# Look-ups and one-hots spread over eight steps, and all counts per bin on ScalarE while the left half of the columns is sorted

## The diff under test

All 48 counts go to ScalarE. VectorE packs the keys at once, sorts the left 512 columns by themselves (nine levels), then takes the counts, packs the fillers and sorts the right 512 columns; the tenth level goes over all 1024. The deviations of `x` are taken in the second merge instead of the first, the table rows start one merge later, and the turn of a table row is issued one row ahead of its product. In the windows each of the eight steps has one `spread`, one `onehots_t` and one `look_up`: the last four of super-block k + 1 in the first four steps, the first four of k + 2 in the last four. One-hots for the sums are made four tiles at a time, two steps ahead, and released by additions rather than by sums. Core of the diff:

```diff
-    CUTS_ACT = CUTS // 2
+    CUTS_ACT = CUTS
...
             normalise(0, 0)
+            normalise(1, 1)
...
-                    normalise(b + 1, 1 - u)
+                    normalise(b + 2, u)
...
-            def one_hot(batch, w):
-
-                for t in range(BATCH):
-                    act.activation(onehot[:, w, t, :], iota_1[:, :], ACT.Abs, scale=-1.0, bias=slot_s[:, ds(batch * BATCH + t, 1)]).then_inc(s_near, 1)
...
+            def one_hot(step, q):
+
+                half = onehot[:, q // 2 % 2, q % 2 * PER:(q % 2 + 1) * PER, :]
+                for t in range(PER):
+                    act.activation(half[:, t, :], iota_1[:, :], ACT.Abs, scale=-1.0, bias=slot_s[:, ds(step * PER + t, 1)]).then_inc(s_near, 1)
...
-                    if q % 2 == 0:
-                        if q or gathered is not None:
-                            act.wait_ge(s_sum, k * T + q * PER)
-                        one_hot(k * (STEPS // 2) + q // 2 + 1, (q // 2 + 1) % 2)
-                    if q < 4:
-                        onehots_t(n, 2 * q)
-                        onehots_t(n, 2 * q + 1)
-                    if q == 4:
+                    if q < STEPS // 2:
+                        onehots_t(n, q + STEPS // 2)
+                    elif q == STEPS // 2:
+                        if gathered is not None:
+                            copy_ids(n + 1, u)
                         copy_looked_up(n)
-                weights(n, 1 - u)
+                    if q >= STEPS // 2 and gathered is not None:
+                        onehots_t(n + 1, q - STEPS // 2)
+                    if q == STEPS - 1:
+                        weights(n, 1 - u)
+                    act.wait_ge(s_add, k * T + (q + 1) * PER)
+                    one_hot(k * STEPS + q + 2, (q + 2) % STEPS)
...
+            def turn_rows(b, u):
+                pe.wait_ge(s_xh, b + 1)
+                for k in range(KD):
+                    last = pe.transpose(ps[:, 4 + u, k * P:(k + 1) * P], xh[:, u, k * P:(k + 1) * P], ident[:, :])
+                last.then_inc(s_xhp, 1)
...
-                turn_ids(n)
-                for q in range(4):
-                    sum_step(k, u, q, (0, PER // 2))
-                    if q:
-                        look_up(n, 2 * q - 1)
-                    spread(n, 1 - u, 2 * q)
-                    sum_step(k, u, q, (PER // 2, PER))
-                    look_up(n, 2 * q)
-                    spread(n, 1 - u, 2 * q + 1)
-                turn_hr(n, 1 - u, gathered)
...
+                for q in range(STEPS):
+                    if q == half:
+                        turn_hr(n, 1 - u, gathered)
...
                     sum_step(k, u, q, (0, PER // 2))
+                    if q < half:
+                        look_up(n, half + q - 1)
+                        spread(n, 1 - u, half + q)
+                    elif q == half:
+                        look_up(n, STEPS - 1)
+                        if more:
+                            turn_ids(n + 1)
+                    elif more:
+                        look_up(n + 1, q - half - 1)
+                        spread(n + 1, u, q - half)
                     sum_step(k, u, q, (PER // 2, PER))
...
-            for k in range(CUTS_ACT, CUTS):
-                dve.wait_ge(s_dve, own.value)
-                own.add(dve.tensor_scalar(key_b[:, 0:DUMMY_AT], src_i[:, 0:DUMMY_AT], float((k + 1) * P), 0.0, ALU.is_ge, ALU.add,
-                                          accum_out=at_least[:, 1 + k:2 + k]))
...
             pack_keys(0, DUMMY_AT)
+            sort_half(0)
...
+            sort_half(1)
+            now, then = (key_a, key_b) if LOG_SN * (LOG_SN - 1) // 2 % 2 == 0 else (key_b, key_a)
+            now, then = row_stages(LOG_SN, now, then)
...
-                if q == 1:
+                if q == 2:
                     inverse_std_x()
```

More of the change, by code:

```diff
@@ L324, in gat_moe_block @@
         end_at, start_at, carry_at = P, 2 * P, 3 * P
-        ids_at = 3 * P
         factor_at = 2 * P
@@ L503, in copy_ids @@
                 act.wait_ge(s_ids, n + 1)
-                act.activation(ids_t[:, u, :], ps[:, 1, ids_at:ids_at + P // 2].bitcast(BF16), ACT.Copy, scale=STEEP).then_inc(s_idst, 1)
+                act.activation(ids_t[:, u, :], ps[:, SPREAD, 0:P // 2].bitcast(BF16), ACT.Copy, scale=STEEP).then_inc(s_idst, 1)
             def onehots_t(n, j, at_start=False):
@@ L515, in onehots_t @@
                 act.activation(half, half, ACT.Relu, scale=-1.0, bias=ones[:, 0:1]).then_inc(s_oht, 1)
-            def one_hot(batch, w):
-                for t in range(BATCH):
-                    act.activation(onehot[:, w, t, :], iota_1[:, :], ACT.Abs, scale=-1.0, bias=slot_s[:, ds(batch * BATCH + t, 1)]).then_inc(s_near, 1)
[L521 to L524, removed]
+            def one_hot(step, q):
+                half = onehot[:, q // 2 % 2, q % 2 * PER:(q % 2 + 1) * PER, :]
+                for t in range(PER):
+                    act.activation(half[:, t, :], iota_1[:, :], ACT.Abs, scale=-1.0, bias=slot_s[:, ds(step * PER + t, 1)]).then_inc(s_near, 1)
+                act.wait_ge(s_near, (step + 1) * PER)
+                half = half.rearrange("p t n -> p (t n)")
+                act.activation(half, half, ACT.Relu, scale=-1.0, bias=ones[:, 0:1]).then_inc(s_onehot, 1)
             def copy_looked_up(n, at_start=False):
@@ L545, in _ @@
                 act.wait_ge(s_hst[u], 16 * (BINS // 2))
-            one_hot(0, 0)
             copy_ids(0, 0)
@@ L550, in _, with window @@
             copy_looked_up(0, at_start=True)
+            copy_ids(1, 1)
+            for q in range(2):
+                one_hot(q, q)
+            for j in range(STEPS // 2):
+                onehots_t(1, j)
             weights(0, 0)
-            def window(k, u, gathered):
+            def window(k, u, gathered=None):
                 n = k + 1
@@ L559, in window @@
                         place_targets(n + 1, u)
-                    if q == 0:
-                        copy_ids(n, 1 - u)
-                    if q % 2 == 0:
-                        if q or gathered is not None:
-                            act.wait_ge(s_sum, k * T + q * PER)
-                        one_hot(k * (STEPS // 2) + q // 2 + 1, (q // 2 + 1) % 2)
-                    if q < 4:
-                        onehots_t(n, 2 * q)
-                        onehots_t(n, 2 * q + 1)
-                    if q == 4:
-                        copy_looked_up(n)
-                weights(n, 1 - u)
+                    if q < STEPS // 2:
[3 more added lines that the diff above has]
+                            copy_ids(n + 1, u)
+                        copy_looked_up(n)
+                    if q >= STEPS // 2 and gathered is not None:
[4 more added lines that the diff above has]
+                    one_hot(k * STEPS + q + 2, (q + 2) % STEPS)
             with act.Fori(0, BLOCKS // 2 - 1) as i:
@@ L575, in _ @@
                     window(i * 2 + u, u, i + 1)
[L576 to L581, removed]
+            window(BLOCKS - 2, 0)
+            for q in range(STEPS - 2):
+                act.wait_ge(s_add, (BLOCKS - 1) * T + (q + 1) * PER)
+                one_hot((BLOCKS - 1) * STEPS + q + 2, q + 2)
+            act.wait_ge(s_add, TILES + 2 * PER)
             act.memzero(x_sb[:, NB - 1:XB, :]).then_inc(s_passed, 1)
@@ L643, in table_rows @@
                         b = i * 2 + u
[L644 to L647, removed]
+                        turn_rows(b + 1, 1 - u)
                         pe.wait_ge(s_xht, b + 1)
@@ L666, in _, with turn_ids @@
                 n = turn_keys(sort_buffer(q, 0), n, 0, (0, 1))
-                if q == 1:
[L668 to L671, removed]
-                n = turn_keys(sort_buffer(q, 1), n, 2, (1, 0))
-                ahead = min(done + 3, BINS // 2) if q < LOG_P else BINS // 2
-                table_rows(done, ahead)
-                done = ahead
+                if q >= 3:
+                    ahead = done + (1 if q < 5 else 2)
+                    table_rows(done, ahead)
+                    done = ahead
+                n = turn_keys(sort_buffer(q, 1), n, 2, (1, 0))
+                if q >= 2:
+                    if q == 2:
+                        pe.wait_ge(s_wx, 1)
+                        turn_rows(0, 0)
+                    ahead = min(done + 3, BINS // 2) if q < LOG_P else BINS // 2
+                    table_rows(done, ahead)
+                    done = ahead
             turn_keys(sort_buffer(LOG_P + 1, 0), n, 0, (0, 1))
             PE_ = mybir.EngineType.PE
-            def turn_ids(n):
-                pe.transpose(ps[:, 1, ids_at:ids_at + P // 2].bitcast(BF16), slot_b16[:, ds(n * T, T), :].rearrange("p t h -> p (t h)"),
+            def turn_ids(n, at_start=False):
+                if not at_start:
+                    pe.wait_ge(s_abs, n * STEPS)
+                pe.transpose(ps[:, SPREAD, 0:P // 2].bitcast(BF16), slot_b16[:, ds(n * T, T), :].rearrange("p t h -> p (t h)"),
                              ident_b[:, :]).then_inc(s_ids, 1)
```

(75 more changed lines are left out.)

## The computation

```python
h = (layernorm(x) @ W).reshape(N, H, F)
h_l = (a_l * h).sum(-1); h_r = (a_r * h).sum(-1)
e = leaky_relu(h_l[row] + h_r[col], 0.2)
ex = jnp.exp(e - segment_max(e, row)[row])
att = ex / segment_sum(ex, row)[row]
out = segment_sum(att[:, :, None] * h[col], row)      # row = src, col = dst
```

## Where the time went without the edit

| | before |
|---|---|
| median of three runs | 1886.0 us (1881.87 to 1889.13) |
| profiled execution, own time | 1884.43 us |
| its span | 1882.3 us |
| mean granted TensorE clock | 0.837 of full speed |
| busy TensorE / VectorE / ScalarE / GpSimd | 68% / 68% / 52% / 43% of the span |
| gathers (line 426) | 832, mean 959 ns, 798.2 us in all |
| sums on TensorE (line 739) | 1664 passes (two a tile), 595.0 us |
| additions on VectorE (line 1124) | 832, 350.9 us |
| weighing on VectorE (line 1108) | 208, 251.4 us |
| one-hots on ScalarE (lines 520 and 524) | 253.4 and 137.1 us |

### Profiler output for the unedited kernel

The page is one execution under the profiler, slowest core; times in us unless marked ns, Lnnn a source line. Parts: engine busy times, 40 slices in busy tenths (PEclk is TensorE's granted clock), DMA queues, the critical chain, the costliest instruction groups (busy, mean ns, idle before and its releaser), DMA issues.

```text
span 1882.3 us, 26074 instructions
## 1 busy us (share of the span) xinstructions
PE 1283.7 (68%) x5456; PEld 860.9 (46%) x5457; DVE 1276.0 (68%) x2924; ACT 977.6 (52%) x2313; POOL 812.4 (43%) x858
## 2 busy tenths in 40 slices
PE   0037653467676777777676776776774679999997
PEld 0024432244444544445444454454542246676675
DVE  8998896456777766667777676667778635545545
ACT  7733336356656666666656666666654422222222
POOL 0000006777777777777777777767730000000000
PEclk9997776678878788787788788778778789999999
DMA  5001102333333333333333333333464010000000
GB/s 170 0 17 37 43 34 72 107 106 108 106 107 103 100 102 102 102 99 99 102 102 100 103 100 102 103 97 102 94 51 137 0 51 23 22 11 22 11 22 25
DMA packets 71396, 140.96 MB, mean 75 GB/s; under 512 B 17032, under 2 KB 43974, under 8 KB 71366
## 3 DMA queue, kind: packets, MB, share of 16 engines
q0 software_dynamic: 39936, 110.81, 23.2%
q1 hardware_dynamic: 31430, 29.82, 4.8%
HBM read 127.51 MB, written 13.06 MB: 75 GB/s over the span
## 4 chain that ended last, share of the span: by engine, by line
issue 36%; PE 22%; DVE 19%; ACT 16%; POOL 3%; DVEq 2%; ACTq 1%; DMA 0%; POOLq 0%
PE ps L739 10%; ACT arena_b L520 5%; DVE arena_a L1124 5%; ACT arena_b L513 4%; PE ps L702 4%; PE ps L651 4%; ACT arena_b L515 3%; DVE arena_a L949 3%; PE ps L692 3%; POOL rows_x L426 3%; DVE arena_a L950 3%; ACT arena_b L524 2%; DVE rows_x L1108 2%; DVE arena_a L910 1%; PE ps L659 1%
## 5 line engine op out<-in xcount | busy, mean ns | idle before, releaser
L426 POOL DMA_INDIRECT rows_x<-h_table,idx x832 | 798.2, 959 | 582.8 <-issue 527.8
L739 PE MATMUL ps<-rows_x,arena_b 128*128 128x260 f32 x1664 | 595.0, 499 | 69.7 <-DVE rows_x L1108 50.5
L1124 DVE TENSOR_TENSOR arena_a<-arena_a,ps 128x260 f32 x832 | 350.9, 422 | 290.7 <-PE ps L739 221.9
L739 PEld LDWEIGHTS ps<-rows_x,arena_b 128*128 128x128 f32 x1664 | 368.5, 245 | 157.6 <-issue 63.2
L1108 DVE TENSOR_TENSOR rows_x<-rows_x,ps 128x1024 f32<-128x1024 f32 x208 | 251.4, 1219 | 12.1 <-ACT rows_x L535 0.7
L520 ACT ACTIVATE arena_b<-iota,slot_s 128x128 f32<-128x128 f32 x832 | 253.4, 387 | 11.1 <-PE ps L739 11.1
L513 ACT ACTIVATE arena_b<-ps,minus_n 128x512 bf16<-128x512 f32 x208 | 142.3, 684 | 174.5 <-PE ps L692 174.4
L441 POOL TENSOR_TENSOR r<-ve,half_col 128x4 f32<-128x4 f32 (+1 forms) x13 | 12.7, 977 | 479.4 <-DVE ve L1311 479.4
L702 PE MATMUL ps<-hl_parts,arena_b 128*128 x832 | 115.6, 184 | 133.6 <-ACT arena_b L515 132.8
L619 ACT ACTIVATE arena_a<-ps,b_sb 128x512 f32<-128x512 f32 (+1 forms) x104 | 68.9, 663 | 256.4 <-PE ps L827 256.1
L702 PEld LDWEIGHTS ps<-hl_parts,arena_b 128*128 128x128 bf16 x832 | 82.3, 99 | 243.2 <-issue 226.6
(11 more groups left out here) (249 smaller groups left out, 1335.9 us busy)
## 6 DMA issues: line engine op xcount, KB each, us to landing
rows_x<-h_table,idx POOLq DMA_INDIRECT x832
h_table<-arena_b SPq DMA_DIRECT2D x50, 130.0 KB, 1.9
rows_x<-in_x_dram SPq DMA_DIRECT2D x1, 6144.0 KB
out_dram<-arena_b SPq DMA_DIRECT2D x12, 512.0 KB, 2.8
rows_x<-in_x_dram SPq DMA_DIRECT2D x1, 4096.0 KB, 14.8
rows_x<-in_x_dram SPq DMA_DIRECT2D x1, 2048.0 KB
arena_b<-in_L_ffn_W_dram SPq DMA_DIRECT2D x4, 512.0 KB, 4.7
arena_a<-in_src_dram SPq DMA_DIRECT2D x1, 390.5 KB, 3.1
```

The source lines that it names most:

```text
L426: pool.indirect_dma_start(out=rows[:, u, t, :], out_offset=None, in_=h_table, in_offset=bass.IndirectOffsetOnAxis(ap=idx[:, u, t:t + 1], a ...
L739: pe.matmul(ps[:, 4 + t % 4, 0:HW], onehot[:, q // 2 % 2, t % BATCH, :], rows[:, u, t, :], start=True, stop=True).then_inc(s_sum, 1)
L1124: dve.tensor_tensor(where, where, ps[:, 4 + t % 4, 0:HW], ALU.add).then_inc(s_add, 1)
```

## On the chip

The kernel now needs 2.8% less time.

The changed kernel took 1834.09 us (median of four runs, 1832.74 to 1834.88); the kernel before, beside it, 1887.57 us. The ratio is 0.972, 95% interval 0.9695 to 0.9744. The profiled execution spans 1832.1 us, 50.2 us less than the 1882.3 us of before. TensorE's mean granted clock is 0.848 of full speed (0.837 before). In eight windows, before (first line) and after, it is 0.80 and 0.81, nearly the same. The columns are the stretch, its length, the busy time of TensorE, its weight loads, VectorE, ScalarE and GpSimd with their instructions, the granted clock, the share of the DMA engines and GB/s.

What follows compares the result with a forecast made beforehand. The windows were taken as held up by sums coming late from crowded look-ups, with GpSimd's gathers close behind. From 1886 us, 38 us for windows and net 10 us for the sort came off: 1838 us, range 1812 to 1868.

Steps and rivals of the forecast that it cites:

- a floor of 39.5 to 40 us: In the windows: GpSimd, gathering almost without a break, can go no faster than about 39.5 to 40 us a window.
- The gather that waits: In the windows: the third gather of a window's four groups waits for late sums.
- about 33 us of work a window: In the windows: VectorE's work, given that it waited 8.9 us a window for sums.
- The term of the windows: Window loop: spreading the look-ups gives 40.6 us a window, 1.6 us less, in 24 windows: 38 us.
- The sum for the windows: Window loop: 38 us saved in total over 24 windows.
- The row sort: Sort before the merges: ends about 10 us earlier, with VectorE's own counts, 23.2 us, off the path.
- A half stage: Row sort: a stage over half the columns takes an estimated 0.79 us, against 1.33 us for a full stage.
- The counts were to be ready: Row sort: ScalarE's 48 counts end near 52 us, just when the products of the weights, near 50, are done.
- The merges: After the row sort: second merge may stall about 4 us for ScalarE's squares; earlier table-row turns give back about as much.
- The rival: Windows: late-step look-ups delay sums, TensorE at half clock, 0.6 us more a window, 1900 us; slower by over 0.5%: chance 0.07.

## Review

### Why the prediction held, and where its terms were off

**The main cause.** The kernel became faster, 1887.57 to 1834.09 us, because the look-ups no longer crowd the first half of a window. With the new sort, spread look-ups and the one-hots in batches as before, the windows took 40.2 us and the kernel 1834.74 us; with the new sort, the new one-hots and crowded look-ups, 42.0 us and 1877.41 us. Between the traces of before and after, the windows' pace fell from 42.1 to 40.2 us, 44.6 us in 23 windows. The sort brought another 14.4 us, and the window before last took back 7.3 us.

**That the gathers had a floor of 39.5 to 40 us, just below the pace of before: right, a little low.** It was worked out as the pace, 42.2 us, less the 2.7 us a window that GpSimd waited for sums. Of these, 0.30 us in each of the 30 waits is the gap that stands before every gather; without it the wait is 2.0 us and the floor 40.1 us, against the 40.0 us of 32 gathers 1.25 us apart. With a quarter of the gathers left out, the windows of before stayed at 42.1 us, so there the other engines set the pace; those of the changed kernel fell from 40.2 to 36.1 us, so here the gathers do. The spread took about 6 us from the loop over TensorE, VectorE and ScalarE (42.1 to 36.1 us), though a part of that may be the clock's, which was 0.80 in the one run and 0.87 in the other. Only 2 us of it could be had, because GpSimd gathers 32 times 1.25 us. The share of busy time would not have told this: GpSimd is called busy 44% of the span, and 76% of eight windows in which it issues one gather after the other.

Two readings on the way were off, and the sum does not hang on them. The gather that waits was said to be the third of a window's four groups; it is the second, which starts when 16 of the 32 tiles are summed, at the end of the four crowded steps. VectorE was said to hold about 33 us of work a window; it was busy 29.4 us.

In those windows the DMA engines are busy 0.42 of the time while GpSimd issues without a break but for 0.30 us a gather. The Trainium skill, page "Perfetto Trace Analysis", section on what "DMA-bound" means, lists the issuing engine's track, solid with DMA slices, as a limit apart from the DMA engines; the trace agrees, with 0.95 of every 1.25 us in gathers.

**The term of the windows, 1.6 us each in 24: under-sized, and one window was missed.** The pace fell by 1.9 us, almost to the floor of 40.0 us, since the other engines need clearly less than that. But the window that prepares the last super-block grew from 41.5 to 48.9 us. The sum for the windows, 38 us, came out close (44.6 less 7.3) only because the two errors cancel, and that was luck.

**The row sort, that it ends 10 us earlier: right.** The first merge started at 105.13 us in place of 114.63 us, 9.5 us earlier. A half stage was put at 0.79 us and took 0.79 us. The counts were to be ready just when VectorE had done the products of the weights; it waited 3.0 us for them.

The Trainium skill, page "VectorE: DVE Perf Modes", section "The TRN2 errata", gives (N + 151) / 0.96 ns for one fp32 tensor-tensor add, 691 ns at 512 elements; by the same formula 256 elements take 424 ns, an estimate. The trace agrees for the minima and maxima of the sort, with 0.69 and 0.42 us. Two operations of half the length thus cost 0.15 us more than one of the full length; a stage has a minimum and a maximum, and two half stages cost 1.59 us where one full stage costs 1.33 us.

**The merges, a stall of 4 us for the squares and as much back: wrong.** There was no stall. When VectorE came to the deviations in the second merge at 126.2 us, ScalarE was already done with the squares and waited 2.9 us for VectorE; before the change it had waited 14.8 us, and that slack took in the 22 us of later counts together with the move by one merge. The merges, from the first scaled key to the first gather, took 172.6 us in place of 177.7 us, so that the first gather came 14.6 us earlier where 10 us were expected. How these 5.1 us come about stays open: with the rows turned only just before their product, the first gather came 1.6 us later, no more than it differs between traces of kernels that have the same code up to there (277.69 to 279.60 us), and the merges still took only 174.1 us. In the chain of waits over the merges the products of the table rows were the largest part before, 37.4%; after, VectorE's minima and maxima are 41.0% and 35.9%.

**The rival, that TensorE stays at half clock and the late look-ups delay the sums, 1900 us: did not come.** The granted clock in eight windows was 0.80 of full speed before and 0.81 after, and 0.79 with spread look-ups and the one-hots in batches, and the pace fell to 40.2 us all the same; VectorE's longest wait for a sum fell from 3.3 to 0.9 us.

### What to carry to other kernels

Before work is spread out to shorten a loop, look for the engine that will set the pace next and how close it is: here a loop shortened by about 6 us gained 2 us, for the gathers, on an engine called busy 44% of the span, needed only 5% less time than the loop. Take the wait that such an engine shows per turn of the loop, less the gap that it has before every instruction, as the upper bound of the gain: here 2.0 us, of which 1.9 us came. To tell an engine that sets the pace from one that follows, cut its work by a quarter in both versions and look at the pace: where the engine follows, the pace stays.

### What was not expected of the hardware

The last gathers are slow. The changed kernel's busy time by stretch near the end of the gathers (busy TensorE, its weight loads, VectorE, ScalarE and GpSimd; then granted clock, share of the DMA engines, GB/s):

```profile
1290.00:1300.00 10.00, 7.35 (x35) 5.47 (x36) 5.01 (x12) 3.30 (x9) 7.56 (x9) 0.66 0.41 107
1300.00:1310.00 10.00, 7.95 (x37) 5.09 (x36) 8.15 (x26) 7.16 (x16) 7.56 (x9) 0.73 0.90 88
1310.00:1320.00 10.00, 8.49 (x40) 6.10 (x39) 8.26 (x17) 8.18 (x19) 7.56 (x9) 0.76 1.00 80
1320.00:1330.00 10.00, 5.13 (x32) 3.25 (x30) 8.03 (x15) 8.56 (x20) 7.56 (x9) 0.93 1.02 82
1330.00:1340.00 10.00, 0.00 (x0) 0.00 (x0) 0.00 (x0) 0.00 (x0) 0.80 (x1) 0.50 0.99 80
```

GpSimd issues at the same pace, yet from about 1302 us on the DMA engines are full at 80 GB/s, where they moved 107 GB/s at 0.41. Work piles up: they stay full for some 10 us after the last gather was issued at 1330.8 us, and its rows are used 12.4 us after that. TensorE stands still for 17.0 us meanwhile, which makes this window 7.3 us longer than before. Before the change the same stretch (1360 to 1390 us) had a share of 1.00 at 79 to 82 GB/s, but its rows were wanted only at 1395.0 us, 11.7 us after the last issue, and held up one weight load by 0.25 us: the slower windows hid it. The last tiles hold fillers whose targets are all cut down to one spare row of the table, so that many reads go to one address; that this is the reason was only argued, no run has tried it with the fillers aimed at different rows.
